# Reordering waits, row moves, result adds and gate loads in an attention and mixture-of-experts kernel

## The edit

Four places in the order of work differ; the computation is the same. The wait for the slots moves from the start of GpSimd's first batch to its first scatter. In ScalarE's and VectorE's expert loop the moves of the next expert's rows come before the sigmoid and the gate multiply (weigh). GpSimd's adds of expert e - 1 come after the whole of hidden(e), no longer after its second tile. SyncE loads the gates (which waits for those adds) after all eight units, no longer between the fourth and the fifth.

```
 SyncE
                 for u in range(UNITS):
-                    if u == KU and not first:
-                        next_gates(e)
                     wait_lo(sp, e, u)
                     load_unit(e + 1, u)
+                if not first:
+                    next_gates(e)
 ScalarE
-                sigmoids(e - 1)
                 if not last:
                     row_moves(e + 1)
+                sigmoids(e - 1)
                 hidden(e, False)
 VectorE
-                weigh(e - 1)
                 if not last:
                     row_blocks(e + 1, False)
                     row_moves()
+                weigh(e - 1)
 GpSimd
             def scatter(b, k, j):
                 n = b * J + j
+                if b == 0 and k == 0:
+                    pool.wait_ge(index_ok, 1)
                 settle()
...
             def batch(b):
                 last = b == B - 1
-                if b == 0:
-                    pool.wait_ge(index_ok, 1)
...
-            def hidden(e, first):
+            def hidden(e):
                 for f in range(FC):
...
-                    if f == 1 and not first:
-                        add_y(e - 1)
...
             with pool.Fori(1, E) as e:
-                hidden(e, False)
+                hidden(e)
+                add_y(e - 1)
             add_y(E - 1)
```

More of the change, by code:

```diff
@@ L1074, in hidden @@
                        ).then_inc(h_lo_ok, 1)
-                    if f == 1 and not first:
-                        add_y(e - 1)
-            hidden(0, True)
+            hidden(0)
             pool.wait_ge(based, 16 * B)
             with pool.Fori(1, E) as e:
-                hidden(e, False)
+                hidden(e)
+                add_y(e - 1)
             add_y(E - 1)
```

## What the kernel has to compute

```
x = x + (softmax(Q2 K2^T / s) - alpha * softmax(Q1 K1^T / s)) @ V   # Q1, K1 are equal in all rows: the second softmax is a mean of V
xk, xr = x + dxprev * time_maa_k, x + dxprev * time_maa_r            # dxprev: the row before minus the row
slot = e_idx * C + pos  where pos < C                                # rank of the token in its expert
h = square(relu(expert_in @ w_key));  y = (h @ w_value)[slot]
x = x + sigmoid(xr @ w_recept.T) * y
```

## The kernel as it stood

| what | before |
|---|---|
| time, median of 3 runs | 1196.57 us (1196.52 to 1197.87) |
| the profiled execution: time, span | 1193.72 us, 1192.0 us |
| granted clock of TensorE, mean | 0.954 |
| TensorE matmul busy | 1078.3 us, 90% |
| VectorE busy | 795.3 us, 67% |
| GpSimd busy | 593.6 us, 50% |
| ScalarE busy | 549.7 us, 46% |
| chain that ended last: TensorE, VectorE, issue, GpSimd | 52%, 17%, 12%, 10% |
| h_lo (L1073), hsq (L1070), mean of one on GpSimd | 773 ns, 954 ns |

### One profiled run, no edit

How to read it: one execution, slowest core, us unless ns; L and a number is a source line. 1 busy time by engine, 2 the same in 40 slices (tenths; PEclk the granted TensorE clock), 3 DMA queues, 4 the chain that set the end, 5 groups by cost and what they waited for, 6 DMA issues and landing times.

```text
span 1192.0 us, 16376 instructions
## 1 busy us (share of the span) xinstructions
PE 1078.3 (90%) x5378; PEld 894.9 (75%) x5378; DVE 795.3 (67%) x1202; ACT 549.7 (46%) x1088; POOL 593.6 (50%) x574
## 2 busy tenths in 40 slices
PE   7991999999999999999999978799888888888896
PEld 5880887788887888877888857677777777777775
DVE  5563488468687387885586873866666667766752
ACT  3341345334344343453343433655666566555553
POOL 0006445473355535454733547355566555555556
PEclk9995999999999999999999989899999999899989
DMA  7400001402114003122004114677677677777743
GB/s 275 186 1 0 18 27 71 150 10 83 42 46 178 35 1 115 36 71 115 9 21 167 52 71 159 222 199 206 194 207 218 197 221 220 213 207 213 215 113 53
DMA packets 78056, 144.14 MB, mean 121 GB/s; under 512 B 5416, under 2 KB 40232, under 8 KB 75960
## 3 DMA queue, kind: packets, MB, share of 16 engines
q1 hardware_dynamic: 67608, 116.22, 28.2%
q0 software_dynamic: 10400, 27.31, 9.7%
HBM read 108.86 MB, written 34.65 MB: 120 GB/s over the span
## 4 chain that ended last, share of the span: by engine, by line
PE 52%; DVE 17%; issue 12%; POOL 10%; ACT 6%; DMA 2%; POOLq 1%; SPq 0%; ACTq 0%; DVEq 0%
PE ps L1088 17%; PE ps L1090 16%; PE ps L1089 16%; POOL out L1058 4%; DVE ps L748 3%; POOL hsq L1070 3%; DVE wu_lo L629 2%; DVE xr L769 2%; DVE row_t L842 2%; POOL h_lo L1073 2%; ACT ps L557 1%; POOL dx L1013 1%; ACT relu L578 1%; DVE prob_t L798 1%; DVE neg_max L793 1%
## 5 line engine op out<-in xcount | busy, mean ns | idle before, releaser
L1070 POOL TENSOR_TENSOR hsq<-relu 128x256 f32<-128x256 f32 x112 | 106.8, 954 | 165.2 <-ACT relu L578 165.2
L629 DVE TENSOR_TENSOR wu_lo<-w_raw,wu_hi 128x1024 fp32r<-128x1024 f32 x126 | 157.7, 1280 | 41.1 <-ACT wu_hi L427 40.6
L1088 PE MATMUL ps<-wu_hi,h_hi 128*128 128x512 f32 x256 | 116.8, 456 | 53.3 <-DVE wu_lo L629 47.0
L1090 PE MATMUL ps<-xe_hi,wu_lo 128*128 128x256 f32 x512 | 144.9, 283 | 0.0
L1089 PE MATMUL ps<-xe_lo,wu_hi 128*128 128x256 f32 x512 | 144.9, 283 | 0.0
L1088 PE MATMUL ps<-xe_hi,wu_hi 128*128 128x256 f32 x512 | 144.8, 283 | 0.0
L961 POOL TENSOR_TENSOR x<-x,b_row 128x512 f32<-128x512 f32 x31 | 40.0, 1289 | 187.8 <-DVE x L734 125.2
L494 ACT ACTIVATE prob<-ps,neg_max 128x1024 f32<-128x1024 f32 x32 | 35.8, 1117 | 206.6 <-DVE neg_max L793 206.6
L427 ACT ACTIVATE wu_hi<-w_raw 128x1024 fp32r<-128x1024 f32 x128 | 129.6, 1050 | 0.0
L1088 PEld LDWEIGHTS ps<-wu_hi,h_hi 128*128 128x128 f32 x256 | 53.5, 209 | 87.5 <-issue 57.5
L748 DVE COPY ps<-prob_t 32x256 f32<-32x256 f32 (+1 forms) x288 | 114.9, 399 | 5.0
(11 more groups left out here) (172 smaller groups left out, 2603.3 us busy)
## 6 DMA issues: line engine op xcount, KB each, us to landing
w_raw<-in_L_cond_w_key SPq DMA_DIRECT2D x64, 512.0 KB, 5.9
w_raw<-in_L_cond_w_value SPq DMA_DIRECT2D x64, 512.0 KB, 5.1
g_row<-gate_slots SPq DMA_DIRECT2D x16, 514.0 KB, 3.8
x_in<-in_x SPq DMA_DIRECT2D x8, 1024.0 KB, 5.8
x<-in_x SPq DMA_DIRECT2D x4, 2048.0 KB, 8.4
out<-x SPq DMA_DIRECT2D x4, 2048.0 KB, 8.1
xrow<-xk_slots SPq DMA_DIRECT2D x16, 512.0 KB, 5.2
wv_raw<-in_L_cond_Wv SPq DMA_DIRECT2D x2, 1024.0 KB, 11.7
```

Of the source, the lines that this page charges most:

```text
L629: tt(out, in_, hi_part.bitcast(F32), ALU.subtract).then_inc(done, 1)
L1070: tt(hsq[:, f % 2, :], relu[:, f % 2, :], relu[:, f % 2, :], ALU.mult).then_inc(hsq_ok, 1)
L1088: nc.tensor.matmul(out, l_hi, r_hi, start=start, stop=False)
L1090: return nc.tensor.matmul(out, l_lo, r_hi, start=False, stop=stop)
```

## Timing with the edit

Change in run time: +4.7%.

The changed kernel takes 1253.19 us (median of 4 runs, 1251.64 to 1254.38) against 1196.94 us: ratio 1.0468, 95% interval 1.0450 to 1.0486, so it is 56 us slower. The profiled execution took 1252.57 us.

A forecast was written before the change was run, and what follows sets the result against it. Took a per-expert loop through the late adds and SyncE's wait as the bound: 28.4 us, +7 over 13 experts, about 4 back at the ends, so +3; first batch -16: about 1184, put at 1186 us for load contention, 8 in 10 within 1164 to 1208.

The forecast's parts named there:

- the first part: First batch: with the slot wait at the first scatter, GpSimd's column sum runs under the score work; 16 us saved of 20.
- VectorE's next maximum: First batch: VectorE's index chain stays and still holds this maximum, so only 16 us of the 20 are saved.
- the loop: Expert stage: SyncE waits for the adds after all unit loads, next rows behind that wait; 28.4 us per expert.
- the sum of 28.4 us: Expert stage: the loop's terms added up, 0.55 us longer per expert than now, +7 us over 13 experts.
- row transpose to the first tile on GpSimd: Expert loop: row transpose, moves, sigmoid and relu take 4.3 us.
- eight tiles on GpSimd: Expert loop: GpSimd's eight f take 11.5 us.
- the issue of two adds: Expert loop: GpSimd's two add issues take 4.7 us.
- landing behind the issue's end: Expert loop: the adds land 2.7 us behind their issue's end, 5.3 us from its start.
- gates and rows, from the adds to the rows' landing: Expert loop: gates 3.8 us and the rows behind them, together 5.2 us.
- escape the loop: Expert stage: the first and last experts stay outside the loop and give back about 4 us.
- 5 us per expert as free: Expert stage: TensorE's own work is about 23 us of one expert's 27.85 us, so 5 us look free.

## Looking back

### Why the prediction was wrong, and where it was right

**The main cause of the measured outcome.** The result adds were moved behind the last tile of an expert, and in SyncE's program the load of the next rows stands behind the wait for those adds. So the adds, the issue of the gate load, the row load, the row transpose, the row moves, the sigmoid and the next expert's tiles run one after the other, once per expert: 33.81 us instead of 27.96, over 13 experts 76 us. The first attention batch gave 22.6 us back, and the two ends of the expert stage took 5.2 more. Two runs show it from both ends. With the adds alone put back to their old place the changed kernel took 1172.7 us instead of 1253.2. With all adds late and only the row load issued ahead of SyncE's wait, it took 1181.8 us. The 9 us between these two runs lie behind the last row transpose (64.4 against 73.6 us to the end); in the second run the last sigmoid waits 14.1 us for the gates there.

**Right: the direction of the first part.** The prediction held that TensorE waits in the first batch for GpSimd's sum of V, which the wait for the slots keeps back. With this edit alone the kernel took 1172.2 us, 24 us less than before. The size was too small: 16 us were counted. The full wait of TensorE was 27.27 us, not 20, and VectorE's next maximum, which was thought to hold TensorE up afterwards, cost it little: the wait for the probabilities behind that maximum was 1.7 us, and with two other short waits nearby 4.4 us came in place of the 27.27.

**Right: the loop.** The prediction named the loop with its stations (adds, SyncE's wait, gates and rows, transpose, moves, sigmoid, tiles) and held that it would set the time per expert. It is the chain that the trace of the changed kernel shows, but for the gates: their load runs beside the row load there, not ahead of it.

**Wrong: the length of the loop.** The step that failed is the sum of 28.4 us for one turn of the loop, 0.55 us above the old time per expert. Measured from one first relu to the next (916.00 to 950.04 us) the loop takes 34.04 us. Term by term:

| term | predicted, us | measured, us |
|---|---|---|
| row transpose to the first tile on GpSimd (946.14 to 950.49) | 4.3 | 4.35 |
| eight tiles on GpSimd (916.45 to 931.19) | 11.5 | 14.74 |
| the issue of two adds (931.19 to 935.97, gap before it counted in) | 4.7 | 4.78 |
| landing behind the issue's end (935.97 to 939.25) | 2.7 | 3.28 |
| gates and rows, from the adds to the rows' landing, and the hand-over to VectorE (939.25 to 946.14) | 5.2 | 6.89 |
| sum | 28.4 | 34.04 |

The largest error, 3.2 us, is in GpSimd's tiles. The prediction gives no rows for its 11.5 us; they are close to eight times the 1.4 us that each of the first two tiles of an expert took beside VectorE's row moves. In the kernel before, the same eight tiles, adds not counted, took 2.81 + 10.42 = 13.23 us (852.57 to 855.38 and 859.49 to 869.91 us); the means of the page, 7 x 0.954 + 8 x 0.773 = 12.9 us, said so too. The other 1.5 us came with the change, and they lie in the third and the fourth tile: 3.35 us before (859.49 to 862.84), 4.86 us after (919.22 to 924.08). Before, GpSimd issued the adds while VectorE split two weight units (855.78 to 858.61 us). With the adds gone from there, these two tiles run beside those splits. From GpSimd's timelines, before and then after, and from VectorE's after:

```profile
859.49 1.20 POOL L1070 TENSOR_TENSOR hsq<-relu 128x256 f32<-128x256 f32 x1
...
861.46 0.61 POOL L1070 TENSOR_TENSOR hsq<-relu 128x256 f32<-128x256 f32 x1
```

```profile
919.22 0.61 POOL L1069 TENSOR_TENSOR hsq<-relu 128x256 f32<-128x256 f32 x1
919.91 1.85 POOL L1072 TENSOR_TENSOR h_lo<-hsq,h_hi 128x256 fp32r<-128x256 f32 x1
921.71 1.59 POOL L1069 TENSOR_TENSOR hsq<-relu 128x256 f32<-128x256 f32 x1
...
928.77 1.59 POOL L1069 TENSOR_TENSOR hsq<-relu 128x256 f32<-128x256 f32 x1
```

```profile
919.93 2.90 DVE L629 TENSOR_TENSOR wu_lo<-w_raw,wu_hi 128x1024 fp32r<-128x1024 f32 x2
...
928.43 1.47 DVE L629 TENSOR_TENSOR wu_lo<-w_raw,wu_hi 128x1024 fp32r<-128x1024 f32 x1 [0.90 <-ACT wu_hi L427]
```

The same square takes 0.61 us beside the gate multiply (918.61 to 920.02 us on VectorE) and 1.59 us beside a split that started 0.34 us earlier; that split takes 1.47 us, where one beside GpSimd's issue of the adds took 1.23 (857.38 us in the kernel before). The Trainium skill, "SBUF — State Buffer", section "Who interferes with whom", says that a VectorE instruction with two SBUF inputs contends with a GpSimd instruction that reads SBUF. These rows agree in that the split has two such inputs, w_raw and wu_hi; no run here changed the split's inputs alone.

The second error, 1.7 us, is in the loads. The gate load had been taken at its 3.8 us and the rows at 1.4 more. In fact the row load was issued 1.0 us behind the gate load (939.49 and 940.49 us) and took 5.6 us from there. The landing of the adds took 0.6 us more than counted.

A smaller term failed too: the first and the last expert were to escape the loop and give back about 4 us. The first gave back 2.3, but 7.5 us were lost behind the last row transpose. The last expert's gate load waits for the late adds too, and its sigmoid waited 14.46 us for the gates, where it had not waited before. With the adds alone put back, that last stretch took 64.4 us in place of 69.0, against 61.5 in the kernel before; the cause of the remaining 2.9 us is open.

**What a shorter sum would have shown.** The slack of the rows could be read in the kernel before: their load was issued at 869.79 us, landed 5.5 us later at 875.3, and the transpose that needs them began at 877.13, so 1.8 us of slack. The change moves the issue of the first add from 3.45 us to 15.38 us behind the expert's first relu (855.58 - 852.13 and 931.38 - 916.00), 11.9 us later. The gate load no longer has the four units behind it, which gives back 5.3 (the row load came 6.3 us behind the gate load before and 1.0 after). The sigmoid now stands in the path with 1.06. An estimate from these rows: 11.9 - 1.8 - 5.3 + 1.06 = 5.9 us per expert; 6.2 were measured between these two experts (34.04 - 27.85) and 5.85 on the mean. Two of its rows, the 15.38 and the 1.0, are of the changed kernel. With the eight tiles as the kernel before shows them, 1.5 us shorter, the estimate is 4.4 us per expert, 57 us over 13 experts: already far more than the first batch gives back. The delay of one event against the slack of what hangs on it needs fewer terms than the whole loop.

**Not the cause.** Putting the sigmoid and the gate multiply back ahead of the row moves left 1241.2 us (one run) and 32.78 us per expert; the reorder of those two costs 1.0 us of the 5.85. Putting the gate load back between the units gave 1318.8 us (one run); loading it last saves 5.1 us per expert once the adds are late. TensorE's matmul work is nearly the same, 1081.7 against 1078.3 us busy. Its granted clock does fall behind the 7 us of standing still, to a mean of 0.56 from 916 to 921 us, near the lower of its two levels (1.2 GHz), but the standing still came first, GpSimd's eight tiles, which the loop runs through, follow each other in the timeline without gaps of over 0.1 us (916.45 to 931.19), and with the adds in their old place the mean clock of the run was 0.964 in place of 0.944.

**What stays open.** The prediction also read 5 us per expert as free, since it put TensorE's own work at about 23 us. The profile has TensorE's matmuls busy for 24.9 of 27.9 us in one expert of the kernel before, at a granted clock of 0.94, so 3 us of it were idle. What sets these 27.9 us was not found: no kernel that was run came under 27.88 us per expert, though the wait of the relu for the adds was gone in one of them. In that one, with late adds and early rows, the chain that ended last goes through adds, gate load, sigmoid and tiles, at 28.08 us per expert. What an expert would take with the gates loaded into a second buffer was not tried.

### What to carry to other kernels

A wait in the program of an engine that only issues loads holds every later load, also those that have nothing to do with it. So before an event is moved later, list all that stands behind its waits in the waiting engine's order, and compare the delay with the slack of each of those loads in the trace: here 12 us of delay met 1.8 us of slack for the rows. When a reorder closes a loop from one iteration to the next, take the terms of the loop from the rows of a whole iteration, not from its undisturbed beginning.

### What the runs showed of the hardware

- A square of 128 x 256 floats on GpSimd took 0.61 us beside VectorE's gate multiply and 1.59 us beside its weight split; its mean rose from 0.954 to 1.006 us with the change, and that of the subtraction h_lo from 0.773 to 0.888 us.
- An indirect add of 128 rows of 2 KB to device memory landed 5.2 us behind the start of its issue (934.02 to 939.25 us), and the issue of two of them held GpSimd for 4.6 us (931.38 to 935.97 us).
- SyncE issued the gate load and the row load, both ready to go, 1.0 us apart, with 0.37 us shown for each.
- The load of the next rows (512 KB) landed 5.6 us behind its issue in the changed kernel, and 8.2 us behind it where four unit loads of 512 KB had been issued just ahead of it.
- TensorE stood still for 27.27 us in the first batch of the kernel before, with a granted clock of 0.50 from 95 to 115 us, the lower of its two levels (1.2 GHz); the two matmuls of the mean row then took 2.07 us. In the changed kernel, at a granted clock of 1.00, they took 1.10 us.
